# Audio tower on one core: front end for two steps at once, full 128-row contraction chunks, and a new order on every engine

**Profiler page.** The page is one execution under the profiler, slowest core; times in us unless marked ns, Lnnn a source line. Parts: engine busy times, 40 slices in busy tenths (PEclk is TensorE's granted clock), DMA queues, the critical chain, the costliest instruction groups (busy, mean ns, idle before and its releaser), DMA issues. The chain is left out here.

```text
span 447.8 us, 9572 instructions
## 1 busy us (share of the span) xinstructions
PE 347.6 (78%) x2947; PEld 252.3 (56%) x2947; DVE 218.8 (49%) x698; ACT 184.0 (41%) x544; POOL 184.6 (41%) x333
## 2 busy tenths in 40 slices
PE   1042749979999999989989998730299999999990
PEld 0021313455666665555656665320299999999990
DVE  1001024504567777773757753451176765775530
ACT  1000222334555555552535553310286565764440
POOL 4000001101232466663555666466107545855664
PEclk9999999998999999995969995555589999999996
DMA  2524940001111222221212222110563454510002
GB/s 76 160 117 120 241 100 8 5 1 21 15 31 32 33 48 50 50 49 36 36 34 33 33 34 34 31 26 7 130 167 99 85 144 107 136 28 2 2 6 28
DMA packets 62811, 26.79 MB, mean 60 GB/s; under 512 B 40776, under 2 KB 60375, under 8 KB 62634
## 3 DMA queue, kind: packets, MB, share of 16 engines
q1 hardware_dynamic: 50330, 19.89, 19.2%
q10 hardware_dynamic: 5264, 4.87, 4.2%
q0 software_dynamic: 7168, 1.43, 2.5%
HBM read 17.18 MB, written 10.98 MB: 63 GB/s over the span
## 5 line engine op out<-in xcount | busy, mean ns | idle before, releaser
L1471 POOL DMA_INDIRECT out<-ye,tok x32 | 65.7, 2054 | 60.5 <-DVE ye L1334 53.5
L773 PE MATMUL psum<-wprh,hidh 128*100 128x192 f32 x192 | 49.2, 256 | 0.8 <-DVE hidl L1325 0.8
L775 PE MATMUL psum<-wprh,hidl 128*100 128x192 f32 x192 | 48.5, 253 | 0.0
L774 PE MATMUL psum<-wprl,hidh 128*100 128x192 f32 x192 | 48.4, 252 | 0.0
L1443 POOL DMA_INDIRECT slots<-xl,atu x32 | 33.4, 1042 | 8.7 <-issue 7.5
L758 PE MATMUL psum<-xeTh,wfch 96*128 96x400 f32 x96 | 34.2, 356 | 0.8 <-DVE xeTl L1299 0.8
L1093 DVE TENSOR_TENSOR prod<-psum,hcoef 73x768 f32<-73x768 f32 x32 | 30.5, 953 | 8.6 <-PE psum L527 8.6
L759 PE MATMUL psum<-xeTl,wfch 96*128 96x400 f32 x96 | 33.9, 353 | 0.0
L760 PE MATMUL psum<-xeTh,wfcl 96*128 96x400 f32 x96 | 33.7, 351 | 0.0
L1325 DVE TENSOR_TENSOR hidl<-gelu,hidh 128x400 fp32r<-128x400 f32 x48 | 27.0, 572 | 11.8 <-ACT gelu L1023 11.3
L773 PEld LDWEIGHTS psum<-wprh,hidh 128*100 128x100 f32 x192 | 31.8, 166 | 1.7 <-DVE hidl L1325 1.7
(11 more groups left out here) (209 smaller groups left out, 900.9 us busy)
## 6 DMA issues: line engine op xcount, KB each, us to landing
wfc<-in_c_fc SPq DMA_DIRECT2D x6, 576.0 KB, 4.6
wpr<-in_c_proj_e SPq DMA_DIRECT2D x6, 576.0 KB, 5.9
slots<-fill ACTq DMA_DIRECT2D x8, 306.2 KB
xe<-slots SPq DMA_DIRECT2D x8, 306.2 KB
kx<-qk SPq DMA_DIRECT2D x96, 12.5 KB, 2.0
vdram<-v SPq DMA_DIRECT2D x16, 96.0 KB
pack_ffn<-in_ffn SPq DMA_DIRECT2D x1, 1332.5 KB, 18.9
vx<-vdram SPq DMA_DIRECT2D x64, 18.8 KB
```

The source lines that it names most:

```text
L773: mm(dst, hidh[:, m, qs], wprh[:, e % 2, m], start=m == 0, stop=False)
L774: mm(dst, hidh[:, m, qs], wprl[:, e % 2, m], start=False, stop=False)
L775: last = mm(dst, hidl[:, m, qs], wprh[:, e % 2, m], start=False, stop=m == MC - 1)
L1471: pool.indirect_dma_start(out, bass.IndirectOffsetOnAxis(ap=tok[e % 2][:, q:q + 1], axis=0), ye[e % 2][:, q], None, bounds_check=TOKENS - ...
```

**Timings so far.**

| What | Time |
|---|---|
| Median of 3 runs | 447.83 us (447.0 to 450.54) |
| Profiled execution | 449.6 us |
| its span, first to last instruction | 447.8 us |
| PE busy in the span | 347.6 us, 78% |
| DVE, ACT, POOL busy | 218.8, 184.0, 184.6 us (49%, 41%, 41%) |
| Bytes moved by DMA | 26.79 MB |

**Reference program.**

```python
power = |rfft(frames * window)| ** 2                # 51 bins
mfcc = log(power @ mel.T + 1e-6) @ dct.T
h = mfcc @ w_proj + b_proj                          # 192 wide
u = layernorm(h)
z = causal_conv3(u @ W_lin.T + b_lin) + conv_b      # x0, x1, v
v = v + u
for i in 0, 1:
    v = v + softmax(x_i) * (fft_conv(filter_i, v) + B_i * v)
h = h + v + v @ W_out.T + b_out
x = layernorm(h)
x = x + causal_attention(layernorm(x) * ln1) @ c_proj.T
logits = (layernorm(x) * ln2) @ w_g.T               # top 2 of 8, softmax over them
y = sum over the two experts: p * (gelu(x_e @ c_fc[e]) @ c_proj_e[e])
h = h + x + y
```

**Patch.**

- `run` has a sister `pair`, and the front end works two steps at once: 8 pairs with tiles of 200 columns in place of 16 steps with 100. x3 holds two steps, lm and x3 are copied once for a pair.
- Contraction chunks: products that took 128 rows and then 64 rows (q, k, v, the output) now take 128 rows both times, with zeros in the weights; the last head group of yT uses one half of the columns.
- pack_lin has 128 rows in place of 97 (31 rows of zeros), and the loads of x3init stand ahead of taps and addc.
- `fill` is 128 rows of 5 slots, so that five transfers with long contiguous rows fill the table; they and the weights of the first two experts are issued behind v0 of steps 1, 3 and 5. Expert weights are stored so that each partition's row is contiguous.
- The stages stand in a new order on each engine with new lags, and new PSUM banks. vxd(i) stands in the same trip as vdd(i); ef stands ahead of scatter on POOL; e_wh(0) and e_wl(0) stand behind the loops.
- Many `need` waits are left out where another wait implies them; some new ones come with the new banks.

```diff
-    "lin": (DC + 1, [("wc3", DC + 1, 2, KW, XR), ("wlin", DC + 1, 2, 3 * D)]),
+    "lin": (W, [("wc3", DC + 1, 2, KW, XR), ("wlin", DC + 1, 2, 3 * D)]),
...
-        fill = sb("fill", [SR, SQ, ROW])
+        fill = sb("fill", [W, FQ, ROW])
...
+        def pair(stage, i):
+            if 0 <= i < NT and i % 2 == 0:
+                stage(i // 2)
...
-            for j in range(NT + 10):
-                run(vxd, j - 7)
-                run(store, j - 10)
-                run(lmd, j)
+            for j in range(NT + 8):
+                run(kxd, j - 5)
                 run(vdd, j - 6)
-                run(x3d, j - 1)
-                run(kxd, j - 5)
+                pair(lmd, j)
+                run(vxd, j - 6)
+                run(store, j - 8)
+                pair(x3d, j - 1)
...
-                    mm(strips(q[:, to]), wqb[DB:, cq], valid(hi[DB:]), start=False, stop=True)
-                    last = mm(strips(k[:, to]), wqa[0:DB, ck], valid(lo[0:DB]), start=False, stop=True)
+                    mm(strips(q[:, to]), wqb[:, cq], valid(hi), start=False, stop=True)
+                    last = mm(strips(k[:, to]), wqa[:, ck], valid(lo), start=False, stop=True)
...
             def v0_(i):
...
                 f(v0[i % 3], pv0, ACT.Copy).then_inc(S["v0"], 1)
+                if i == 1:
+                    empty_slots()
+                if i in (3, 5):
+                    e = i // 2 - 1
+                    bulk(wfc[:, e].rearrange("p k f -> p (k f)"), a["c_fc"][e], f"in_exp{e}")
+                    bulk(wpr[:, e].rearrange("p m d -> p (m d)"), a["c_proj_e"][e], f"in_exp{e}")
...
-                if j == NT + 11 - 4:
-                    e_wl(0)
...
+            e_wl(0)
             e_xTl(0)
```

More of the change, by code:

```diff
@@ L464, in _, with spec @@
             pe.wait_ge(S["prep_ve"], PREP_VE["m3t1"])
-            def spec(i):
-                if i == 2:
+            def spec(p):
+                if p == 1:
                     pe.wait_ge(S["in_frames"], 16)
[L469 to L492, removed]
@@ L494, in zx, with mel, gq @@
-            def zx(i):
+                need(pe, "pw", p)
+                mm(pspec, dft[:], frames[:, 2 * p * R:2 * (p + 1) * R], start=True, stop=True).then_inc(S["spec"], 1)
+            def mel(p):
+                pe.wait_ge(S["pw"], p + 1)
+                need(pe, "ex", 2 * p - 6)
+                need(pe, "v", 2 * p - 9)
+                mm(pmel, melT[:], pw[p % 2], start=True, stop=True).then_inc(S["mel"], 1)
+            def gq(p):
+                pe.wait_ge(S["lm"], p + 1)
+                mm(strips(pgq), gram[:], valid(lm[p % 3][0:LM, :]), start=True, stop=True).then_inc(S["gq"], 1)
@@ L495, in zx, with var, z @@
+            def var(p):
+                pe.wait_ge(S["gp"], p + 1)
+                need(pe, "lnv0", p)
+                mm(pvar, ones41[:], gp[p % 2], start=True, stop=True).then_inc(S["var"], 1)
+            def z(i):
                 if i == 0:
                     pe.wait_ge(S["prep_ve"], PREP_VE["m3"])
-                landed(pe, "x3d", 3, i, KW - 1)
+                landed(pe, "x3d", 3, i // 2, KW - 1)
+                need(pe, "lm", min(i // 2 + 4, NP))
                 need(pe, "ex", i)
@@ L499, in zx @@
                 need(pe, "nmax", i)
[L500 to L508, removed]
+                need(pe, "vTB", i - 1)
@@ L510, in filters @@
+                need(pe, "v", i - 3)
+                x = x3[i // 2 % 3][:, KW - 1 + i % 2 * W:KW - 1 + i % 2 * W + W]
+                mm(px, x, m3[:, 0:2 * D], start=True, stop=True)
+                mm(pv0, x, m3[:, 2 * D:], start=True, stop=True).then_inc(S["z"], 1)
             def filters():
@@ L586, in h @@
                 pe.wait_ge(S["vTB"], i + 1)
[L587 to L590, removed]
+                landed(pe, "lmd", 3, i // 2)
+                need(pe, "vTA", i + 1)
+                need(pe, "vTB", i + 1)
                 if i == 0:
@@ L682, in yT_ @@
                         weigh(g, g, b, b)
-                for b in range(2):
-                    for half in range(2):
-                        last = weigh(half, 2, 2 * half + b, G + b)
+                for b in range(G):
+                    last = weigh(0, 2, b, G + b)
                 last.then_inc(S["yT"], 1)
@@ L689, in ao @@
                 pe.wait_ge(S["yTs"], i + 1)
-                need(pe, "prod0", min(i + 6, NT))
-                need(pe, "prod1", min(i + 5, NT))
-                need(pe, "qks", min(i + 3, NT))
-                need(pe, "lg", i)
-                need(pe, "h2", i)
-                y = yT[i % 2].rearrange("p b s -> p (b s)")
-                mm(pao, y[:, 0:W], wo[:, 0], start=True, stop=False)
-                for half in range(2):
-                    r = slice(half * GD, (half + 1) * GD)
-                    last = mm(pao[r], y[r, W:], wo[r, 1], start=False, stop=True)
+                need(pe, "yTs", i + 1)
+                for c in range(2):
+                    last = mm(pao, yT[i % 2][:, c].rearrange("p b s -> p (b s)"), wo[:, c], start=c == 0, stop=c == 1)
                 last.then_inc(S["ao"], 1)
@@ L1033, in _ @@
             ve.memset(epsc[:, 2:3], EPS * EPS)
-            for p in range(4):
+            for p in range(3):
                 ve.memset(lm[p], 1.0)
@@ L1244, in slot_ @@
                 need(ve, "at", i - 2)
-                need(ve, "over", i - 2)
-                need(ve, "slot", i)
                 for k in range(TOPK):
@@ L1431, in idx @@
                 pool.wait_ge(S["row0"], i + 1)
-                need(pool, "atu", i - 1)
                 pts(over[i % 2], slot[i % 3], float(CAP), NOWHERE, ALU.is_ge, ALU.mult).then_inc(S["over"], 1)
```

466 lines of the change are left out of this document (200 added, 266 removed), and 2 rows, old and new, of the table ppos.

**Forecast.** SyncE's issue time was taken to bound the steps, PE close behind, after a start waiting for loads. 25 + 39 + 189 + 36 + 132.7 (experts) = 421.7 us of span; forecast 421 us, range 400 to 440.

**Outcome.** Faster: a run takes 5.1% less time than it did.

| What | Before | After |
|---|---|---|
| Median of the runs | 449.19 us (447.0 to 450.86, 4 runs) | 426.07 us (423.29 to 428.97, 4 runs) |
| Ratio to before, 95% interval | | 0.949 [0.941, 0.957] |
| Profiled execution, its span | 449.6, 447.8 us | 425.44, 423.6 us |
| PE busy in the span | 347.6 us, 78% | 340.2 us, 80% |

What follows compares the result with a forecast made beforehand.

Steps and rivals of the forecast that it cites:

- pack_lin: Start load: with 128 rows it lands at 7.4 us instead of 28.1, though it grows to 719 KB.
- To the first z: First stage, until PE's first z: ends at 25 us (21 to 54), against 59.44 before.
- I leave 11.0: First stage, from first spec to first z: 11.0 us, from 24.97 without fill issues (9.64) and x3 wait (4.37).
- The filling: Pipeline fill from first z to first kx transfer: 39 us (35 to 45), against 41.35 before.
- The 2 us taken off for pairs: Filling: front-end products twice as wide, once in two trips, save 2 us over three trips.
- no ACT gap over 2 us: Sign to look for: ACT is not held over 2 us at the fill issues.
- The steady part: First to last kx transfer, fifteen gaps: 184.7 us, 189 with the clock, against 175.2 before.
- the clock: Steady part: PE's idle time brings more stretches at TensorE's lower clock; 4 us added (0 to 70).
- The wait: SyncE's queue: vx right behind v out must wait for its landing, losing 2.3 us in each step.
- Rival 1: Steps: the wait for v costs nothing and PE bounds at about 10.3 us a step; about 392 us, chance 0.16.
- The drain: From last kx to last scatter: 36 us after 3 us saved (0 to 6), against 39.1 before.
- The 3 us for the subtractions: Drain: moving e_wl(0) from ahead of the last h2 to behind the last atu would save 3.0 us.

Runs made afterwards that it cites:

- e1: Kernel before with pack_lin given 128 rows in place of 97, nothing else: 428.22 us, 0.954 of before.
- e7: Changed kernel with pack_lin put back to 97 rows, everything else as in the change: 447.34 us, 0.999 of before.
- e6: Changed kernel with the five fill issues moved from behind v0 of step 1 to behind v0 of step 5: 437.91 us, one run.
- e8: Changed kernel with vxd at the end of SyncE's trip and, on POOL, the v2 addition ahead of meta, base and ef: 417.12 us, 0.929 of before.
- e4: Changed kernel with vxd moved to the end of SyncE's trip, behind store and the x3 copies: 412.42 us, 0.915 of before.
- e13: e8 with two of six kx issues per step moved to ACT's queue and half of the store put behind vxd: 405.43 us, 0.896 of before.
- e3: Kernel before with vxd moved right behind vdd of the same step on SyncE's queue, as in the change: 483.37 us, one run.
- e12: Kernel before with e_wh(0) and e_wl(0) moved behind the loops, nothing else: 443.01 us, one run.
- e5: Changed kernel with e_wh(0) and e_wl(0) put back inside the loops, four trips before their end: 424.90 us, one run.
- e2: Kernel before with pack_lin given 98 rows in place of 97, nothing else: 430.21 us, one run.
- e9: Kernel before with pack_lin given 106 rows in place of 97, nothing else: 438.73 us, one run.

**Why the prediction was right, step by step.**

- **pack_lin** was the right place and the right size: 7.4 us forecast, in use at 7.67, and e1 and e7 show from both sides that it carries the result. The sum set 719 KB of 1000 bytes against 576 KB of 1024; in one unit it gives 7.2 us.
- **To the first z** it took 28.0 us, not 25. The step that was off is "I leave 11.0" from the first spec: 13.96. The four products of a pair take 0.87 to 0.99 us each, 3.6 together (the prediction took 2.7 for the filling), and PE works through four pairs' worth ahead of the first z. That was the order of PE at its start, which the prediction did not walk through.
- **The filling** took 40.98 us, not 39. The 2 us taken off for pairs did not come, although PE had less to do (28.69 us busy instead of 34.24); what sets this stage was not found. The fill issues held ACT for 3.99 us in one piece, from 42.84 us ("no ACT gap over 2 us" was wrong), hidden all the same (e6).
- **The steady part** took 186.2 us, forecast 184.7 without the clock. The wait is 2.34 us a step (2.3 forecast); the twelve later gaps add up to 149.7 (148.7), the first three to 36.5 (36.0). Two things in it were wrong. PE waits at yT and vT, hardly at the scores. And for the clock 4 us were added, while only 1.5 are left over, which no run measures apart: at 0.89 on average TensorE was at its lower level for 22% of the part, 41 us, and SyncE's queue, the bound, covered most of it. e8 shows the price once it does not.
- **Rival 1**, PE as the bound at 10.3 us, was right to be a rival: taking the wait away brings it out, first at 11.03 (e4), then at 10.53 (e13). Its condition, that the wait for v costs nothing, is refuted by e3 and e4.
- **The drain** took 37.5 us, not 36, and here the mechanism was wrong. The 3 us for the subtractions hold in the order of before (2.8 by e12), but in the order of the change their place is worth nothing (e5). The wait for v was left out: the last v out is issued 11.56 us behind the last kx (255.09 to 266.65) and was 9.20 behind it before (275.97 to 285.17), 2.4 us more on the same chain. Of these at least 1.5 are SyncE's queue, which issues the store behind v back of the step ahead until 266.61, while ACT has written v by 265.13. What makes up for it stands behind the last v back: from there to the last scatter are 23.0 us in the change (269.57 to 292.58) and 27.0 before (288.07 to 315.06). Which part of the new order gives these 4.0 us was not tested, so that the sum came near is luck.
- **The experts** took 131.0 us, not 132.7; e1 has 131.4 without any change there, and e2, e3 and e9, with the same expert code, have 131.5 to 133.5, so contiguous rows need not be the reason.

The errors, +3.0, +2.0, -2.8, +1.5 and -1.7, add up to 1.9 us of span. That they nearly cancel is partly luck: the positive ones alone are 6.5 us. The rest of the 5.1 us is at the end: 0.7 us was rounded off, and the prediction let the 1.8 us that an execution takes beyond its span cancel against a median 1.8 us below the profiled execution, but after the change the median lies 0.6 us above it.

**What to carry to other kernels.**

Count the rows of a load that the start waits for: 31 rows of zeros were worth 21 us, more than all the reordering as the change has it. On an in-order queue put other issues between a transfer and its reader; this one line decided 14 us. Where TensorE is near its limit, look at where its idle time gathers: with the same 7.5 us of it, eight steps took 89.9 us in e4 and 97.8 in e8.

**What the runs showed of the hardware.**

- A granted clock of 1.00 in the first stages doesn't say that TensorE ran at 2.4 GHz. In e1 the filling has a record, and it is the lower level (same columns as the earlier trace rows):

```profile
37.36:78.68 41.32, 34.25 (x161) 17.14 (x162) 15.60 (x45) 11.64 (x44) 3.96 (x8) 0.50 0.08 20
```

PE's busy time there is that of the filling of before, 34.24 us, at a printed 1.00, and the first z takes 1.62 us in both against 0.81 in the steady part of e4. The Trainium skill ("TensorE: Matmul & The Clock Gate", Part 1: The HAM clock gate) says that the lower level is the default and activity releases it. The durations agree, and so does e13: the filling of the change, with the same 28.69 us of PE busy, is recorded there at 0.50. The 1.00 there most likely means that no record had come yet.
- From the first z to the first kx the profiles of all kernels here show 40.0 to 41.3 us, with pairs or without, and with the lower clock recorded (e1, e13) or not. Pairs take 5.6 us of work from PE there and shorten it by 0.4 us.
